# V one tile earlier, other buffers doubled, and the feed-forward input products as three rounded products

**Trace summary.** One profiled execution on the slowest core, in us unless ns is written; L12 is line 12 of the kernel. 1 busy time (PEld: TensorE's weight loads), 2 busy tenths in 40 slices (PEclk: granted clock), 3 DMA queues, 4 the chain that ended last, 5 costly groups with the idle time before them and its releaser, 6 DMA issues.

```text
span 1916.4 us, 74333 instructions
## 1 busy us (share of the span) xinstructions
PE 1674.8 (87%) x33124; PEld 1324.2 (69%) x33124; DVE 1325.7 (69%) x1586; ACT 1135.4 (59%) x2212; POOL 1055.6 (55%) x899
## 2 busy tenths in 40 slices
PE   6658889989889999988899989899898888999976
PEld 5346677777677777767677777777677776777753
DVE  3646667767767777767777767777777767777732
ACT  3235566665666665665665665665666655666642
POOL 3245566566566565555665564664665665665510
PEclk8778899999999999999999999999999999999998
DMA  3003444343344343353443443442453433343340
GB/s 109 34 11 77 106 123 109 86 108 90 94 123 105 101 109 96 89 132 85 109 99 87 108 119 89 113 106 79 104 126 94 120 86 91 90 113 94 87 111 22
DMA packets 95438, 183.66 MB, mean 96 GB/s; under 512 B 10024, under 2 KB 29440, under 8 KB 95104
## 3 DMA queue, kind: packets, MB, share of 16 engines
q1 hardware_dynamic: 95120, 178.91, 36.6%
HBM read 126.45 MB, written 52.56 MB: 93 GB/s over the span
## 4 chain that ended last, share of the span: by engine, by line
PE 49%; DMA 15%; issue 12%; ACT 9%; POOL 8%; DVE 6%; SPq 1%; POOLq 0%; DVEq 0%; ACTq 0%
PE ps L818 36%; DMA Vw<-v_keep 13%; PE ps L821 12%; ACT sq L434 3%; DVE rotB L684 2%; POOL rotA L327 2%; POOL rotA L346 2%; DVE nrm L690 2%; ACT prob L461 2%; ACT gl L514 1%; POOL wqk L310 1%; DMA v_keep<-Vs 1%; ACT L509 1%; SPq L235 1%; POOL ln_r L351 1%
## 5 line engine op out<-in xcount | busy, mean ns | idle before, releaser
L327 POOL TENSOR_TENSOR rotA<-rotA,rotB 128x1024 f32<-128x1024 f32 x192 | 455.6, 2373 | 310.6 <-DVE rotB L684 310.5
L818 PE MATMUL ps<-wqk,x_hl 128*128 128x512 f32 x1152 | 358.2, 449 | 18.7 <-DVE rotB L684 16.2
L346 POOL TENSOR_TENSOR rotA<-rotA,rinv 128x1024 f32<-128x1024 f32 x192 | 365.4, 1903 | 9.8
L690 DVE TENSOR_REDUCE nrm<-sq 128x16 f32<-128x1024 f32 x192 | 233.1, 1214 | 164.4 <-ACT sq L434 164.4
L680 DVE TENSOR_TENSOR rotA<-ps,rot_tab 128x1024 f32<-128x1024 f32 x192 | 234.5, 1221 | 124.7 <-ACT sq L434 124.4
L434 ACT ACTIVATE sq<-ps 128x1024 f32<-128x1024 f32 x192 | 196.9, 1026 | 199.7 <-PE ps L818 199.4
L450 ACT ACTIVATE qT<-ps 128x512 f32<-128x512 f32 x192 | 114.7, 598 | 305.2 <-PE ps L821 305.2
L818 PEld LDWEIGHTS ps<-wqk,x_hl 128*128 128x128 f32 x1152 | 222.8, 203 | 96.9 <-issue 40.2
L821 PE MATMUL ps<-mats,rotA 128*128 128x128 f32 x1552 | 226.6, 292 | 31.5 <-ACT kT L451 15.7
L818 PE MATMUL ps<-Vw,PT 64*32 64x64 f32 x12288 | 152.4, 231 | 94.4 <-DMA Vw<-v_keep 47.3
L821 PEld LDWEIGHTS ps<-mats,rotA 128*128 128x128 f32 x1552 | 187.7, 150 | 66.6 <-issue 30.6
(11 more groups left out here) (124 smaller groups left out, 2422.8 us busy)
## 6 DMA issues: line engine op xcount, KB each, us to landing
Vw<-v_keep SPq DMA_DIRECT2D x192, 512.0 KB, 6.7
v_keep<-Vs SPq DMA_DIRECT2D x96, 512.0 KB, 3.2
rot_tab<-in_c_rot SPq DMA_DIRECT2D x48, 128.0 KB, 6.4
w_raw<-in_c_wqk SPq DMA_DIRECT2D x11, 512.0 KB, 7.5
wo<-in_c_wo SPq DMA_DIRECT2D x6, 512.0 KB, 7.2
w_raw<-in_c_wv SPq DMA_DIRECT2D x5, 512.0 KB, 7.2
w<-in_c_w SPq DMA_DIRECT2D x6, 342.0 KB
kT<-in_L_attn_x SPq DMA_DIRECT2D x4, 256.0 KB, 4.3
```

Of the source, the lines that this page charges most:

```text
L327: gp.tensor_tensor(rotA[:, g % 2, h, :], rotA[:, g % 2, h, :], rotB[:, h, :], ALU.add).then_inc(add_done[h], 1)
L346: gp.tensor_tensor(qk, qk, rinv[:, h, :].unsqueeze(2).broadcast_to([P, HEADS, HD]), ALU.mult).then_inc(scaled[h], 1)
L690: ve.tensor_reduce(nrm[:, h, :], sq[:].rearrange("p (a d) -> p a d", d=HD), AX.X, ALU.add).then_inc(nrm_done[h], 1)
L818: return te.matmul(o, lhsT, rhs, start=start, stop=stop, **kw)
```

**Old kernel.**

| what | before |
|---|---|
| profiled execution, its own time / span | 1918.23 us / 1916.4 us |
| TensorE (PE) busy | 1674.8 us, 87% |
| PE busy from 1040 to 1330 us (one layer or so) | 264.61 of 290 us, granted clock 0.96 |
| VectorE (DVE) busy | 1325.7 us, 69% |
| ScalarE (ACT) busy | 1135.4 us, 59% |
| GpSimd (POOL) busy | 1055.6 us, 55% |
| chain that ended last, by engine | PE 49%, DMA 15%, issue 12%, ACT 9%, POOL 8%, DVE 6% |
| one GpSimd low part of a rounded weight, 128 x 1024 | 2.36 us |
| one GpSimd low part of a chunk, 128 x 512 | 1.18 us |

**Computes.**

```python
x = x + layernorm(linear_attention(layernorm(x)))           # x: (2, 1024, 128) float32, once
y = layernorm(x)
for i in range(6):                                           # DEPTH = 6
    y = attn_layer(shift_tokens(y), Wqkv[i], q_scale[i], k_scale[i], Wo[i]) + y
    y = ffn_layer(shift_tokens(y), ln_g[i], ln_b[i], W1[i], b1[i], W2[i], b2[i]) + y
return x + layernorm(y)

def attn_layer(x, Wqkv, qs, ksc, Wo):                        # 16 heads of 64, windows of 32 tokens
    q, k, v = heads(x @ Wqkv)                                # 128 -> 3 x 1024
    q, k = rotary(l2norm(q) * qs), rotary(l2norm(k) * ksc)
    # each window of 32 queries sees its own and the previous window of keys, masked
    return merge(softmax(8 * q @ k.T + mask) @ v) @ Wo       # 1024 -> 128

def ffn_layer(x, g, bln, W1, b1, W2, b2):
    a, gate = split((layernorm(x) * g + bln) @ W1 + b1)      # 128 -> 2 x 341
    return a * gelu(gate) @ W2 + b2                          # 341 -> 128
```

**Modification.** V of a tile is computed in the slot in which its Q and K are, one slot earlier. `Vw` gets two buffers and is loaded after the scores of its own tile; `Vs` and `rotA` go from two buffers to one. GpSimd does the Newton step at the end of its slot, behind the weights' and inputs' low parts, which come in halves. The feed-forward input and `W1` are split into rounded high and low parts (`xnh`, `xnl`, `w1h`, `w1l`), and each of the 144 float32 products becomes three rounded ones; this adds one ScalarE and one GpSimd operation per chunk and one of each per layer. Small matrices move between buffers.

```diff
+        w1h = sb("w1h", [P, 2, NB * FB], F32R)
+        w1l = sb("w1l", [P, 2, NB * FB], F32R)
...
-        rotA = sb("rotA", [P, 2, 2, 2 * HALF])
+        rotA = sb("rotA", [P, 2, 2 * HALF])
...
-        Vs = sb("Vs", [P, 2, INNER])
-        Vw = sb("Vw", [P, NW, HALF])
+        Vs = sb("Vs", [P, INNER])
+        Vw = sb("Vw", [P, 2, NW, HALF])
...
-        xn = sb("xn", [P, CH])
+        xnh = sb("xnh", [P, CH], F32R)
+        xnl = sb("xnl", [P, CH], F32R)
...
                 sp.wait_ge(v_evac, g + 1)
-                if g:
-                    sp.wait_ge(av_done, g)
+                if g >= 2:
+                    sp.wait_ge(av_done, g - 1)
                 else:
                     sp.wait_ge(l4_out, 3 * CHUNKS)
-                sp.dma_start(v_keep[(t + 1) * P:(t + 2) * P], Vs[:, g % 2]).then_inc(v_kept, 16)
+                sp.dma_start(v_keep[(t + 1) * P:(t + 2) * P], Vs[:]).then_inc(v_kept, 16)
                 sp.wait_ge(v_kept, 16 * (g + 2))
-                sp.wait_ge(s_done, min(g + 2, NT))
+                sp.wait_ge(s_done, g + 1)
                 for r in range(2):
                     rows = bass.AP(v_keep.tensor, ((t + 1) * P - WIN) * INNER + r * HALF,
                                    [[INNER, 2 * WIN], [WIN * INNER, NW], [1, HALF]])
-                    sp.dma_start(Vw[64 * r:64 * r + 64], rows).then_inc(placed, 16)
+                    sp.dma_start(Vw[64 * r:64 * r + 64, g % 2], rows).then_inc(placed[g % 2], 16)
...
-            def weights_low(l, i):
+            def weights_low(l, i, h):
 
                 pool.wait_ge(whi_done, 3 * l + i + 1)
                 w = wqk[:, l % 2, i] if i < 2 else wv[:, l % 2]
-                gp.tensor_tensor(w[:, 1, :], raw(l, i), w[:, 0, :].bitcast(F32), ALU.subtract).then_inc(wlo_done, 1)
+                at = slice(h * HALF, h * HALF + HALF)
+                gp.tensor_tensor(w[:, 1, at], raw(l, i)[:, at], w[:, 0, at].bitcast(F32), ALU.subtract).then_inc(wlo_done, 1)
...
+            def ffn_weights_low(l):
+                pool.wait_ge(w1hi_done, l + 1)
+                gp.tensor_tensor(w1l[:], w1[:], w1h[:].bitcast(F32), ALU.subtract).then_inc(w1lo_done, 1)
+
+            def xn_low(c):
+                pool.wait_ge(aff_done, c + 1)
+                gp.tensor_tensor(xnl[:], ln_sqr[:], xnh[:].bitcast(F32), ALU.subtract).then_inc(xnl_done, 1)
...
                     ln_pow(c - 2)
                 if s < NT:
                     scale(s, 1)
+                if s + 1 < NT:
+                    add(s + 1, 0)
+                if k == 0 and 0 <= c - 2 < NC:
+                    xn_low(c - 2)
+                if 0 < l < DEPTH and u == 8:
+                    ffn_weights_low(l)
                 if k == 1 and c + 1 < NC:
                     x_low(c + 1)
-                if s + 1 < NT:
-                    add(s + 1, 0)
-                    newton_step(s + 1)
-                l, u = s // TILES, s % TILES
-                if l + 1 < DEPTH and u in (7, 11, 15):
-                    weights_low(l + 1, u // 4 - 1)
+                if l + 1 < DEPTH and 4 <= u < 14 and u % 4 < 2:
+                    weights_low(l + 1, u // 4 - 1, u % 4)
                 if s >= TILES - 5 and (s - (TILES - 5)) % TILES < TPB and (s - (TILES - 5)) // TILES + 1 < DEPTH:
                     table((s - (TILES - 5)) // TILES + 1, (s - (TILES - 5)) % TILES)
+                if s + 1 < NT:
+                    newton_step(s + 1)
...
             def evac_v(g):
                 act.wait_ge(v_done, g + 1)
-                if g >= 2:
-                    act.wait_ge(v_kept, 16 * g)
-                ac.activation(Vs[:, g % 2], ps[:, 4:6, :].rearrange("p a n -> p (a n)"), ACT.Copy).then_inc(v_evac, 1)
+                if g:
+                    act.wait_ge(v_kept, 16 * (g + 1))
+                ac.activation(Vs[:], ps[:, 4:6, :].rearrange("p a n -> p (a n)"), ACT.Copy).then_inc(v_evac, 1)
...
             def centred_square(c):
                 if c:
-                    act.wait_ge(var_done, c)
+                    act.wait_ge(xnl_done, c)
                 ac.activation(ln_sqr[:], ps[:, 7, :], ACT.Square).then_inc(lsq_done, 1)
 
+            def ffn_weights_high(l):
+                act.wait_ge(s_win, 64 * (l + 1))
+                ac.activation(w1h[:], w1[:], ACT.Copy).then_inc(w1hi_done, 1)
+
             def affine(c):
-                if c % CHUNKS == 0:
-                    act.wait_ge(s_win, 64 * (c // CHUNKS + 1))
                 act.wait_ge(lnm_done, c + 1)
-                ac.activation(xn[:], xn[:], ACT.Identity, bias=lnb[:], scale=lng[:]).then_inc(aff_done, 1)
+                ac.activation(xnh[:], ln_sqr[:], ACT.Identity, bias=lnb[:], scale=lng[:])
+                ac.activation(ln_sqr[:], ln_sqr[:], ACT.Identity, bias=lnb[:], scale=lng[:]).then_inc(aff_done, 1)
...
-                if 0 <= s - 1 < NT:
-                    evac_v(s - 1)
+                if s < NT:
+                    evac_v(s)
...
-                if l + 1 < DEPTH and u in (6, 10, 14):
-                    weights_high(l + 1, (u - 6) // 4)
+                if 0 < l < DEPTH and u == 8:
+                    ffn_weights_high(l)
+                if l + 1 < DEPTH and u in (4, 8, 12):
+                    weights_high(l + 1, u // 4 - 1)
...
             def products(g, h):
                 dve.wait_ge(sq_done[h], g + 1)
-                if g >= 2:
-                    dve.wait_ge(t_done[h], g - 1)
                 if g:
+                    dve.wait_ge(t_done[h], g)
                     dve.wait_ge(add_done[h], g)
                 t, j = g % TILES, g % TPB
                 if h == 0 and t < TPB:
                     dve.wait_ge(tab_done, TPB * (g // TILES) + j + 1)
                 tab = rot_tab[:, j]
                 qk = ps[:, 0:2, :].rearrange("p a (h d) -> p a h d", d=HD)
-                ve.tensor_tensor(rotA[:, g % 2, h, :].rearrange("p (a h d) -> p a h d", a=2, d=HD), qk,
+                ve.tensor_tensor(rotA[:, h, :].rearrange("p (a h d) -> p a h d", a=2, d=HD), qk,
                                  tab[:, 0, :].rearrange("p (a d) -> p a d", a=2).unsqueeze(2).broadcast_to([P, 2, 8, HD]),
                                  ALU.mult)
...
@@ -745,7 +776,7 @@
                 dve.wait_ge(bc_done, c + 1)
                 if c:
                     dve.wait_ge(a_done, NB * c)
-                ve.tensor_tensor(xn[:], ps[:, 7, :], ln_xc[:], ALU.mult).then_inc(lnm_done, 1)
+                ve.tensor_tensor(ln_sqr[:], ps[:, 7, :], ln_xc[:], ALU.mult).then_inc(lnm_done, 1)
...
             def v(g):
                 l, c = g // TILES, g // TPC
                 if g % TILES == 0:
-                    pe.wait_ge(wlo_done, 3 * l + 3)
-                pe.wait_ge(t_evac[1], g + 1)
+                    pe.wait_ge(wlo_done, 6 * l + 6)
+                if g:
+                    pe.wait_ge(t_evac[1], g)
                 for h in range(2):
                     ins = split_mm(ps[:, 4 + h, :], x_hl[:, c % 2], (g % TPC) * P, wv[:, l % 2], h * HALF)
                 ins.then_inc(v_done, 1)
 
             def prob_transposes(g):
-                pe.wait_ge(v_evac, min(g + 2, NT))
+                pe.wait_ge(v_evac, min(g + 3, NT))
...
             def av(g):
                 pe.wait_ge(pt_evac, g + 1)
-                pe.wait_ge(placed, PLACED * (g + 1))
+                pe.wait_ge(placed[g % 2], PLACED * (g // 2 + 1))
                 for m in range(PAIRS):
                     for w in range(NW):
                         for r in range(2):
                             ins = mm(ps[WIN * w:WIN * w + WIN, 6 + r, m * HD:(m + 1) * HD],
                                      PT[64 * r:64 * r + 64, m, WIN * w:WIN * w + WIN],
-                                     Vw[64 * r:64 * r + 64, w, m * HD:(m + 1) * HD], skip_group_check=True)
+                                     Vw[64 * r:64 * r + 64, g % 2, w, m * HD:(m + 1) * HD], skip_group_check=True)
                 ins.then_inc(av_done, 1)
...
+            def ffn_in(m, h):
+
+                o, at = ps[0:FB, (6, 7, 5)[m], :], slice(m * FB, (m + 1) * FB)
+                mm(o, w1h[:, h, at], xnh[:], stop=False)
+                mm(o, w1h[:, h, at], xnl[:], start=False, stop=False)
+                return mm(o, w1l[:, h, at], xnh[:], start=False)
+
             def gate(c, m, s):
                 if m == 1:
-                    pe.wait_ge(aff_done, c + 1)
+                    pe.wait_ge(w1lo_done, c // CHUNKS + 1)
+                    pe.wait_ge(xnl_done, c + 1)
                     pe.wait_ge(o_evac, min(s - 2, NT))
                 if m == 2:
                     pe.wait_ge(pt_evac, min(s - 2, NT))
                 if m == 0:
                     pe.wait_ge(xmid_done, min(s - 3, NT))
-                mm(ps[0:FB, (6, 7, 5)[m], :], w1[:, 1, m * FB:(m + 1) * FB], xn[:]).then_inc(g_done, 1)
+                ffn_in(m, 1).then_inc(g_done, 1)
...
-                mm(ps[0:FB, (6, 7, 5)[m], :], w1[:, 0, m * FB:(m + 1) * FB], xn[:]).then_inc(a_done, 1)
+                ffn_in(m, 0).then_inc(a_done, 1)
...
```

(77 more changed lines are left out.)

**Effect.** Faster: a run takes 4.4% less time than it did.

The changed kernel takes 1829.42 us (median of 4 runs, 1823.84 to 1843.56), against 1917.42 us for the kernel before on the same chip: ratio 0.9558, 95% interval 0.9494 to 0.9622. The profiled execution has a span of 1828.8 us, 87.6 us less than before. TensorE's busy time fell from 1674.8 to 1634.7 us and its idle time (span less busy) from 241.6 to 194.1 us, so the gain is 47.5 us of waiting and 40.1 us of busy time.

A forecast was written before the change was run, and what follows sets the result against it. TensorE was taken to bound the kernel. Gains of 25 to 30 us (Vw load), 18 (rounded products) and some 10 (GpSimd order), less 5 for rotA, summed to about 50 us: 1863 us, range 1825 to 1900.

The forecast's parts named there:

- the largest term: TensorE's wait for the load of Vw, 47.3 us over 45 slots, should go; 25 to 30 us counted as gain.
- The reason given for the late load: Load of Vw: the single buffer lets it start only when the tile before has been used; 6.99 us a time.
- The rounded products: 144 float32 input products on TensorE, 0.95 us each, become three rounded ones at 0.71 to 0.93 us; 18 us less.
- The GpSimd order: On GpSimd, the later Newton step puts the low parts into its idle time; worth some 10 us.
- `rotA` with one buffer: A tile's rotary products wait for the transposes of the tile before, 0.87 us behind the qk product; 5 us charged.
- The forecast's way to a slower kernel: Single rotA makes rotary products limit each slot, 0.7 us more in 96 slots; about 1935 us; slower: 0.05.

**Why the prediction was right, and where a term was wrong.**

**The time and the sign.** Forecast were 1863 us and 1825 to 1900; measured were 1829.4 us, faster by 4.4%. The gain was 88 us where the sum had about 50. That the time still lies in the range, by 4 us, is partly luck: the largest term was much too small, and another brought no gain in time that the runs resolve.

**The main cause is when the load of the V rows (`Vw`) starts.** With the changed kernel's load put back behind the scores of the next tile, and everything else of the change kept, the time is 1922.9 us, ratio 0.9987 to the kernel before: nothing is left of the gain. With V, its buffers and single `rotA` alone (float32 products, old GpSimd order) the time is 1850.0 us, ratio 0.9631. Before, a load could start only at the end of one slot and was needed early in the next; TensorE's `av` waited for it, the scores came after `av`, and the next load after those scores. That loop set the pace: transfers have 15% of the chain that ended last before, 23% with the load put back, and 0% after. Starting the load in the same part of the slot, but a slot earlier, opens it.

**The step that failed: of the 47.3 us of wait for the load, 25 to 30 us were to come back.** The forecast left out the rest because the wait for the rotary products lies right behind it in the slot. The term was mis-sized by a factor of two and a half to three. V alone gained 71 us by the ratio (1 less 0.9631, of some 1920 us); putting the late load back costs 82 us by the ratios (0.9987 less 0.9558) and 93 us by the medians (1922.9 less 1829.4, from separate sets of runs). Three things were missed.
- The whole wait came back. The profile of V alone has 48.3 us less idle time on TensorE than the kernel before, about as much as the 47.3 us of the row.
- The row of the wait did not hold all that a late load costs. In the kernel before, TensorE also waited 31.7 us for `ln_r`, in the same part of the slot and just behind the load. In 14 slots of the layers it had waited for `ln_r` and not for the load; with the load late and the `ln_r` wait gone (2.7 us), it waits for the load in 13 of them, 15.4 us in all. In the other slots the wait for the load is 65.3 us instead of 47.3. That is what one would expect of a load that sets the pace: what is saved elsewhere turns into waiting for it.
- The clock. After a stop the granted clock fell to the lower level and stayed there for a few microseconds (0.55 and 0.59 in the two windows behind a stop of 2.33 us). In the layers it was 0.95 to 0.98 before and 0.99 after. Late load against early load, with the same instructions, TensorE's busy time differs by 25.8 us; V alone against the kernel before, it differs by 19.8 us. The forecast took every duration as fixed. The Trainium skill, "TensorE: Matmul & The Clock Gate", in "HAM oscillation — how this bites in real kernels", says that waits for a DMA between bursts of matmuls let the clock fall and that the next burst starts slow. In this trace the work behind the stop is slow too, with eight transposes in 1.52 us instead of 1.03, but the stop of 2.33 us was not put down to a DMA of data; only 0.25 us shortly before it was a wait for the load.

**The reason given for the late load was half right.** The forecast blamed the single buffer. But in the kernel before the condition that came last was the scores of the next tile. With that one number changed, and one buffer, the wait for the load fell to 0.9 us, and the kernel became slower: 1951.7 us, ratio 1.014. TensorE then stopped for 117.2 us in all with nothing shown to wait for (62.0 us before), mostly close behind the issue of a load. These stops are late instructions: all 39 of over 1 us in the layers end 1.2 to 1.7 us after a 16 KB packet of the instruction queue has landed, and so do all 28 in the kernel before. That the load makes the packets late is argued from the place of the stops and not shown by itself, and stops come without a load too. The Trainium skill, "Runtime: NRT & Kernel Launch", in "Instruction fetch mechanics", says that an engine's program is refilled in 16 KiB blocks through a DMA queue of its own and that the cost of crossing such a block is "mostly hidden". The trace has such packets, 262 in the kernel before, and most are hidden; the 28 stops there make 55 us, and the 39 with the earlier load 110 us. In the changed kernel the load runs behind the scores, with fewer small matmuls about, and still lands in time. Whether the second buffer alone would do that, with V one slot late as before, was not run.

**The rounded products: 18 us forecast.** As work the size was right: TensorE is busy 17.3 us less with them (1634.7 against 1652.0), and three products with the half of Q and K behind them take 3.73 us instead of 4.13. The two prices behind the forecast were not alike, though. The busy time behind the 0.95 us for a float32 product reaches into the next products (by 0.56 us in the place looked at), while the 0.71 us for three rounded ones is the pace of a dense stretch. From start to start both take 0.73 us, and the saving stands in the work right behind. In time no gain is shown: the kernel with float32 products takes 1835.1 us against 1829.4, and the intervals of the two ratios (0.9494 to 0.9575 and 0.9494 to 0.9622) overlap; by the medians the rounded products save 6 us, by the ratios nothing. In the profiled runs 10.6 us of the 17.3 turned into idle time, with larger waits for gelu (15.3 us, 0.8 with float32 products) and for the gated products (16.8 us after, 13.1 us with float32 products).

**The GpSimd order: 10 us forecast, some 15 measured, but not by the Newton step.** The forecast had no row for this term. Moving only the Newton step back gives 1837.1 us, not resolved. With float32 products, going back to whole low parts at the old slots and to the Newton step first costs 15 us (1850.0 against 1835.1; ratios 0.9631 and 0.9535, whose intervals, 0.9577 to 0.9685 and 0.9494 to 0.9575, lie just apart), and the wait for `ln_r` goes from 3.1 to 24.3 us. In the program a whole low part came at the end of GpSimd's slots 7 and 11, just ahead of the slots in which it makes `ln_r`; the halves lie elsewhere. Whether the whole low parts alone bring the wait back, with the Newton step late, was not run.

**`rotA` with one buffer: 5 us charged.** The wait for the rotary products went from 16.2 us in 23 to 18.2 us in 42 waits. What the single buffer costs is not shown, since no run put the second one back. The 0.87 us in the charge, read as the transposes of the tile before, are those of the attention output in the chain; the transposes of `rotA` in that slot took 1.09 us. The forecast's way to a slower kernel, in which this wait takes the place of the load's, did not come about.

**What to carry to other kernels.**

Ask which loop a transfer closes (load, use, the event that releases the next load): if it sets the pace, the wait in the list is only part of its cost, because other waits lie beside it and the work after a stop can run at a lower clock. Start such a load early, and choose the part of the step in which it runs: here a large transfer that ran into a stretch of many small matmuls went with stops that cost more than the wait that it removed. What is saved on work that was not the limit is worth little until the limit is gone, and then partly becomes new waits.

**What the runs showed of the hardware that was not expected.**

- A load of 1 MB (two transfers of 512 KB) beside dense small matmuls goes with stops of TensorE of up to 6.0 us in which it waits for nothing shown; 117.2 us in all where the load ran into the scores, 62.0 us in the kernel before, 50.0 us after the change.
- These stops are waits for instructions: in the layers of all three kernels each one of over 1 us (39, 28 and 20) ends 1.2 to 1.7 us after a 16 KB packet of the instruction queue has landed. They also come with the DMA engines idle.
- Stops of a few microseconds cost twice: the same instructions took 25.8 us more busy time in the kernel with the late load, at a granted clock of 0.96 to 0.97 instead of 0.99.
